# One store per expert step, issued from SyncE's queue instead of ScalarE's

**Profiler page.** How to read it: one execution, slowest core, us unless ns; L and a number is a source line. 1 busy time by engine, 2 the same in 40 slices (tenths; PEclk the granted TensorE clock), 3 DMA queues, 4 the chain that set the end, 5 groups by cost and what they waited for, 6 DMA issues and landing times. The chain is left out here.

```text
span 2906.7 us, 60657 instructions
## 1 busy us (share of the span) xinstructions
PE 1888.9 (65%) x16605; PEld 1551.4 (53%) x16606; DVE 1759.1 (61%) x4758; ACT 1404.1 (48%) x2753; POOL 1768.1 (61%) x1883
## 2 busy tenths in 40 slices
PE   5446666656666666665666665666567039999890
PEld 4335455545455555554554554555455038998780
DVE  5447767767676776776777676677677121113626
ACT  2425445545554554554555454455453016666762
POOL 0377777777777777777777777777772733003405
PEclk9667687778777777777877877877778569999995
DMA  4455656556566655656656565665662484225636
GB/s 163 159 153 178 194 185 200 169 184 202 167 202 189 187 182 189 203 171 189 202 176 191 183 188 181 190 196 169 189 203 69 147 305 157 70 69 155 203 96 182
DMA packets 227868, 507.96 MB, mean 175 GB/s; under 512 B 43004, under 2 KB 145258, under 8 KB 221278
## 3 DMA queue, kind: packets, MB, share of 16 engines
q0 software_dynamic: 89088, 250.06, 30.1%
q1 hardware_dynamic: 102384, 218.29, 21.5%
q10 hardware_dynamic: 36236, 38.13, 3.7%
HBM read 420.51 MB, written 87.46 MB: 175 GB/s over the span
## 5 line engine op out<-in xcount | busy, mean ns | idle before, releaser
L852 POOL DMA_INDIRECT arena<-table,idx x1639 | 1555.3, 949 | 539.1 <-issue 484.3
L1298 PE MATMUL bank<-arena 128*128 128x264 f32 x3528 | 1022.7, 446 | 59.5 <-issue 59.0
L1298 PEld LDWEIGHTS bank<-arena 128*128 128x128 f32 x3528 | 752.3, 223 | 210.6 <-issue 62.1
L1006 DVE TENSOR_TENSOR arena<-arena,bank 128x1024 f32<-128x1024 f32 x441 | 513.7, 1209 | 9.0 <-DVE end_lo L954 4.7
L1202 ACT ACTIVATE apart<-arena 128x512 f32<-128x512 int32 x441 | 307.0, 717 | 48.7 <-DMA arena<-dst_pad 18.0
L1620 POOL DMA_INDIRECT taken<-queue_out,slot x98 | 99.9, 1019 | 360.1 <-DVEq L1731 213.0
L1210 ACT ACTIVATE arena<-apart,one 128x512 bf16<-128x512 f32 x441 | 302.5, 706 | 0.0
L1191 ACT CAST arena<-to_node_b 128x512 f32<-128x512 bf16 x441 | 240.5, 615 | 120.4 <-PE bank L1298 109.7
L1267 PE MATMUL bank<-ident,a_src 128*96 128x128 f32 x147 | 52.7, 358 | 372.6 <-DVE a_src L933 372.6
L922 DVE TENSOR_TENSOR to_node_b<-arena,bank 128x1536 bf16<-128x1536 f32 x150 | 262.0, 1749 | 12.3 <-DVE end_lo L954 9.9
L1688 DVE TENSOR_TENSOR rows_out<-bank,b_b 128x256 f32<-128x256 f32 x114 | 48.4, 424 | 351.9 <-DMA queue_out<-rows_out 326.3
(11 more groups left out here) (271 smaller groups left out, 2564.3 us busy)
## 6 DMA issues: line engine op xcount, KB each, us to landing
arena<-dst_pad SPq DMA_DIRECT2D x49, 2304.0 KB
arena<-table,idx POOLq DMA_INDIRECT x1639
queue_in<-zeros SPq DMA_DIRECT2D x49, 384.0 KB, 3.7
arena<-in_L_ffn_w_dram ACTq DMA_DIRECT2D x32, 512.0 KB, 11.2
rows_in<-queue_in SPq DMA_DIRECT2D x114, 128.0 KB
queue_out<-rows_out ACTq DMA_DIRECT2D x114, 128.0 KB
queue_out<-zeros SPq DMA_DIRECT2D x49, 256.0 KB, 4.5
xy<-xy_out SPq DMA_DIRECT2D x49, 256.0 KB
```

The lines of the kernel that those rows point to most:

```text
L852: nc.gpsimd.indirect_dma_start(rows[p][:, s, :], None, table[:, :], bass.IndirectOffsetOnAxis(ap=idx[:, p, s:s + 1], axis=0)).then_inc(row ...
L1006: nc.vector.tensor_tensor(r, r, prob[:, s, :].unsqueeze(3).to_broadcast([P, GS, H, HD]), ALU.mult).then_inc(weighted, 1)
L1298: done = nc.tensor.matmul(ps_sum, to_node[:, s, :], rows[p][:, s, :], start=(s == 0), stop=(s == W - 1))
```

**Timings so far.**

| | us |
|---|---|
| time, median of 3 runs (2904.91 to 2913.85) | 2906.76 |
| the profiled execution's own time | 2908.53 |
| its span | 2906.7 |
| TensorE matmul busy | 1888.9 (65%) |
| VectorE busy | 1759.1 (61%) |
| GpSimd busy | 1768.1 (61%) |
| ScalarE busy | 1404.1 (48%) |

**Reference program.**

```python
gate_logits = x @ gate_w + gate_b
topk_vals, topk_idx = jax.lax.top_k(gate_logits, K)          # K = 2 of 16
topk_w = jax.nn.softmax(topk_vals, axis=-1)
h = jax.nn.relu(jnp.einsum('bsh,ehf->bsef', x, w1) + b1)     # 256 -> 512
expert_out = jnp.einsum('bsef,efh->bseh', h, w2) + b2        # 512 -> 256
sel = jnp.take_along_axis(expert_out, topk_idx[:, :, :, None], axis=2)
moe = jnp.sum(topk_w[..., None] * sel, axis=2)
y = x + moe
# y is normed over its 256 columns, scaled by gamma, shifted by beta
```

**Change tried.** The store of block s-4 leaves ScalarE's step and becomes the last part of SyncE's step, behind the load of block s. Its wait, its source, its destination and its semaphore stay as they are.

```diff
@@ SyncE, step(s, p, at_hand)
                 if at_hand(0):
                     after(sp, x_turned, s - 1)
                     sp.dma_start(rows_in[:, p, :], queue_in[bass.ds(s * P, P), :]).then_inc(in_loaded[p], 16)
+                if at_hand(STORE_LAG):
+                    j = s - STORE_LAG
+                    sp.wait_ge(out_ready, j + 1)
+                    sp.dma_start(queue_out[bass.ds(j * P, P), :], rows_out[:, p, :]).then_inc(out_stored[p], 16)
@@ ScalarE, step(s, p, at_hand)
                     last.then_inc(hT_ready, 1)
-                if at_hand(STORE_LAG):
-                    j = s - STORE_LAG
-                    act.wait_ge(out_ready, j + 1)
-                    nc.scalar.dma_start(queue_out[bass.ds(j * P, P), :], rows_out[:, p, :]).then_inc(out_stored[p], 16)
```

**After the run.** The edit hardly moved the run time (-0.4%).

The changed kernel takes 2895.01 us (median of 5 runs, 2893.20 to 2899.12) against 2906.76 us (median of 5 runs as well, 2904.91 to 2913.85). The ratio is 0.996, with a 95% interval of 0.9948 to 0.9972, so it is faster by 8 to 15 us. The profiled execution took 2899.12 us by its own time, and its span is 2897.3 us.

The account below looks back on a forecast made before the run. The prediction took TensorE to set the end of the expert steps, with time to regain only where it stands idle. It summed 2906.8 - 5.5 (head) - 6 (shared steps) to about 2895 us, range 2885 to 2905.

Parts of the forecast that it names:

- That the plain steps give nothing: Plain steps: TensorE is busy for all of 70.00 us, so gains of VectorE or ScalarE there are worth nothing.
- The head: Start of the expert steps: earlier stores from SyncE and ScalarE's lost issue together save about 5.5 us.
- The first part: Head: TensorE's wait of 4.34 us for a bank, behind a block stored late, goes away.
- The second part: Head: the store's issue of 1.37 us leaves ScalarE where TensorE follows it; with the 4.34 us, about 5.5 us.
- The shared steps: Steps beside which nodes are finished: a third of some 20 us of waits comes back, 6 us, an estimate.
- The tail: End of the kernel: gains nothing, as the last stores already leave as soon as their rows are made.
- SyncE's new wait: SyncE's step: its wait for the rows ends before the norm's wait that follows; nothing charged.
- The feared way to the other side: Shared steps: store delays next load 0.35 us in each of 28, head gains nothing: about 2917 us; slower by over 0.3%: 0.05.

**Why the total was right, and two of its terms too large.**

**The cause.** A store that leaves late holds a buffer that VectorE needs. Two places of the kernel could not absorb that: the head (from the first instruction of the experts on TensorE to the up projection of block 10), and the 28 shared steps, in which the nodes of the first part are finished beside the expert work. In the plain steps nothing runs beside. With the stores left on ScalarE at their old place and four buffers of rows in place of two, the head took 79.74 us and the shared steps 124.72 us; the change takes 80.37 and 124.90, and the kernel before 84.22 and 128.93. The kernel with four buffers was 6.2 us faster as a whole than the kernel before (2900.39 us for 2906.59). So it is the wait for the buffer, not the queue's load nor ScalarE's issue time, that the change removed.

**That the plain steps give nothing** was right. In 60 of them from the up projection of block 10 to that of block 70 the time is 224.05 us before and after, though VectorE's wait for the store has gone from every one. TensorE is busy throughout, and it needs that bank only a step later.

**The head**, forecast at 5.5 us (4.34 us of TensorE's wait, and about 1.2 us because ScalarE loses the issue of 1.37 us), gave 3.85 us. The first part held: with the stores of blocks 0 and 1 alone moved the head was 4.36 us shorter, and with all others moved but those two it was 0.42 us shorter. The second part is the step that failed: the issue of 1.37 us was not on TensorE's path. It lies from 2399.99 to 2401.36 us, ScalarE's next copy, at 2402.45, waits for TensorE and not for it, and TensorE works without a break from 2402.30 us to the wait of 4.34 us.

What the head gave instead comes in two pieces. From the start of the experts to the up projection of block 5 the kernel took 58.71 us (2400.04 - 2341.33) and takes 59.98 us (2400.84 - 2340.86) after the change, 1.27 us more. It is hardly chance: in the three kernels in which ScalarE stores blocks 0 and 1 at the end of its step this piece took 58.06 to 58.71 us, in the four in which SyncE does 59.22 to 59.98. ScalarE's last weight load left its issue at 2397.80 us before and at 2398.59 after, which is 1.27 us later counted from the start of the experts. Its loads' issues of up to 4.06 us set its pace there, and taking two stores out from between them did not bring them forward. Why they came later is not shown.

From block 5 to block 10 it is 20.39 us for 25.51, 5.12 us less. That is more than the wait of 4.34 us, and one reason is TensorE's granted clock, which the forecast put at nothing. Behind that wait the clock was 0.50 for 3.41 us, and a down projection took 3.04 us that takes 1.89 at the full clock, the up projection behind it 2.40 us for 1.95. The changed kernel has a wait of 3.87 us for `xT` just ahead of this piece, and behind it the clock was 0.50 for 3.41 us too: an up projection took 3.66 us that takes 2.05 behind other waits.

The Trainium skill says in DMA: Bandwidth & Descriptors, section Queues, rings and completion order, that SyncE and ScalarE each own one ring on each of the same 16 DMA engines, and that descriptors are consumed in ring order within one. The trace of the kernel before fits this: a store issued at 2399.99, behind 512 KB weight loads in ScalarE's queue, took 9.86 us in the chain of waits. It does not show that the order in the ring was the reason, as the DMA engines were busy throughout (a share of 1.05 or 1.06 in each window of 4 us from 2396 to 2408 us). How long the stores from SyncE took among the same loads no wait shows, as nobody waited for them.

**The shared steps**, forecast at 6 us, gave 4.03 us, of which some 0.6 us belong to a stretch of low clock that the profile of the kernel before had and the changed kernel's had not (two kernels with it, one with the stores of these steps on each engine, differ by 3.3 us, and two without it by 3.4 us). The path was the one described: the addition waits for the store, the norm behind it is late, SyncE may not load the next block, and TensorE waits for the load. That last wait fell from 12.8 to 1.4 us. But the term was mis-sized. It was a third of VectorE's wait, on the ground that the loop spans three steps, with the wait taken as some 20 us. Between 2642 and 2775 us that wait was 42.4 us, and a third of it would have been 14 us, more than three times the gain: the wait taken too small hid a share taken too large. And it was not asked what comes next. Behind the load stood ScalarE: TensorE's wait for `xT` rose from 3.3 to 11.9 us and gave most of it back. That ScalarE and what it waits for now hold the pace shows in the changed kernel with one more copy on ScalarE: the copy held ScalarE's stream up by 0.18 us in a step, and the 28 steps took 5.76 us more, 0.21 us each, the plain steps nothing.

**The tail**, forecast at nothing, was 1.06 us shorter, but that is not shown to be the change. With only the stores of blocks 0 and 1 moved, the last stores leave ScalarE as before, and the tail was 71.80 us; with all others moved and those two not, SyncE issues the last ones, and it was 71.78. The first gather behind the last up projection starts 0.61 us sooner after the change (8.34 us for 8.95), but it started after 8.33 us in the first of these two kernels as well, with the last store on ScalarE. What moves the tail was not followed up.

**SyncE's new wait** costs nothing, as was said. The feared way to the other side, with later loads of blocks, did not come: TensorE's waits for those loads became shorter, not longer.

**The sum.** 2895 us was forecast and 2895.01 us measured. That the two meet so closely is luck. Forecast were 5.5 + 6 + 0 = 11.5 us. The profiled executions differ by 9.4 us, of which 0.5 us lie ahead of the experts in code that is the same, 7.9 us in the head and the shared steps, and 1.1 us in the tail. The medians differ by 11.75 us, with an interval of 8 to 15 us. The graph part alone ended within a span of 10 us among eight profiled executions, so a difference of 2 or 3 us between totals says nothing.

**What to carry to other kernels.**

A store that is issued last in a busy engine's step holds its buffer for as long as that engine takes to come to it. Either an engine whose stream is free issues it, or there is another pair of buffers: here both made the same gain in the stretches where it counted, and neither gained anything in 60 steps in which VectorE waited 3.3 us each beside a TensorE that was never idle. So size such a change only in the stretches where the bounding engine is idle, and then ask which wait stands next behind the one that goes. Moving an issue to the front of the same engine's step is no substitute, as it cost the shared steps 12 us more. And a wait can cost more than its own length: in the head of both kernels TensorE waited about 4 us, and behind it the granted clock was 0.50 for 3.41 us.

**What had not been expected.**

- The plain steps took 224.05 us from block 10 to block 70 in all eight kernels, whatever ScalarE, VectorE and SyncE did beside TensorE.
- In the shared steps a transfer of only 512 bytes, issued by ScalarE in every step, cost 9.17 us over 28 steps, more than the store of 128 KB that it stood for. 8.1 us of it are ScalarE's reads of the next expert's number, 24.9 us in all for 16.8. Why they became slower stays open.
- The Trainium skill (Trainium Kernel Development and Optimization, section Key Constraints) says that issuing from several engines "only saves the sequencer's issue time". Here that time was worth nothing, as the kernel with four buffers and all stores on ScalarE shows. The move was worth 7.9 us in the head and the shared steps all the same, because the other stream comes to the store earlier: up to 20 us in the head (2379.55 for 2399.99), and 6 us or more in most of the shared steps, where ScalarE issued the store 5.6 to 9.2 us after its rows were made and SyncE does so after 0.2 to 0.5. The measurement decides.
